# Single instructions of 1024 columns over pairs of PSUM banks, in a macaron RWKV kernel

### What is the reference?

```python
def attn(x):                      # RWKV block; H = 256, key is 4H wide
    h = layer_norm(x, ln1_g, ln1_b); hh = time_shift(h)
    k = (h * tm_mk + hh * (1 - tm_mk)) @ Wk.T      # v, r likewise
    wkv = _wkv_run(k, v, tm_first, tm_decay)       # one step, no history
    x = x + sigmoid(r) * wkv @ Wo.T
    h = layer_norm(x, ln2_g, ln2_b); hh = time_shift(h)
    kk = (h * cm_mk + hh * (1 - cm_mk)) @ Wkey.T
    kv = silu(kk) @ Wval.T
    return x + sigmoid((h * cm_mr + hh * (1 - cm_mr)) @ Wcr.T) * kv

def ffn(x):                       # 8 experts of 176, top 2, bf16; one shared expert in f32
    shared = sigmoid(x @ sg.T) * (x @ su.T) @ sd.T
    routed = sum over experts of comb * ((sigmoid(x @ wg.T) * (x @ wu.T)) @ wd.T)
    return x + shared + routed

x = x + 0.5 * ffn(layernorm(x))
x = x + attn(layernorm(x))
x = x + 0.5 * ffn(layernorm(x))
```

### What does the change do?

The eight PSUM banks become one tensor, and the ring is numbered so that the two sides of a step are neighbouring banks. Then pairs of instructions over the two halves or sides become one of 1024 columns: the copies and splits of the activations, the sigmoid of r, both exponentials, the products of the wkv part, the rounding and splitting of the inputs of k, v and key, and all four steps of the key layer's silu. Each merged instruction waits for both halves of its input, and gives its count for both halves when it ends; the counts themselves stay. In the order of the engines, what stood between the two halves moves behind or ahead of the merged one. The matmuls, the expert steps, the mixes and the key part (L921) stay. The core of the diff:

```diff
-        bank = [ctx.enter_context(nc.psum_tensor(f"bank{n}", [P, S], f32)) for n in range(8)]
+        banks = ctx.enter_context(nc.psum_tensor("banks", [P, 8, S], f32))
+        bank = [banks[:, n, :] for n in range(8)]
         OUT, TR = 4, 6
 
         def ring_bank(n, side):
-            return bank[2 * side + n % 2]
+            return bank[2 * (n % 2) + side]
+
+        def ring_pair(n):
+            return banks[:, 2 * (n % 2):2 * (n % 2) + 2, :]
...
             def r_over_b(b):
 
-                for k in range(KH):
-                    pool.wait_ge(e2_ready, 4 * b + 2 * k + 2)
-                    g.tensor_tensor(e2_inv[:, k, :], e2_inv[:, k, :], sig_r[:, k, :], ALU.mult).then_inc(gain_ready, 1)
+                pool.wait_ge(e2_ready, 2 * b + 2)
+                g.tensor_tensor(e2_inv[:, :, :], e2_inv[:, :, :], sig_r[:, :, :], ALU.mult).then_inc(gain_ready, KH)
...
+            def copy_hi(j):
+
+                act.wait_ge(transposed, KH * (LN_OF_PASS[j] + 1))
+                a(actT_hi[:, j % 2, :, :], banks[:, TR:TR + KH, :], ACT.Copy).then_inc(actT_copied, KH)
...
-                for k in range(KH):
-                    act.wait_ge(dve_read_ring, dve_reads(n) - KH + k + 1)
-                    a(e2[:, k, :], ww_rel[:, k, :], ACT.Exp).then_inc(e2_ready, 1)
-                    a(e2_inv[:, k, :], ww_rel[:, k, :], ACT.Exp, scale=-1.0).then_inc(e2_ready, 1)
+                act.wait_ge(dve_read_ring, dve_reads(n))
+                a(e2[:, :, :], ww_rel[:, :, :], ACT.Exp).then_inc(e2_ready, 1)
+                a(e2_inv[:, :, :], ww_rel[:, :, :], ACT.Exp, scale=-1.0).then_inc(e2_ready, 1)
...
             def key(b, i):
                 n = STEP["key", b, i]
                 if (b, i) > (0, 0):
 
                     act.wait_ge(silu_lo_ready, b * MC + 2 * i)
-                for side in range(2):
-                    m = 2 * i + side
-                    filled(n, side)
-                    a(sig_key[:, m % 2, :], ring_bank(n, side)[:, :], ACT.Sigmoid).then_inc(act_read_ring, 1)
-                for side in range(2):
-                    m = 2 * i + side
-
-                    act.wait_ge(dve_read_ring, dve_reads(n) - 1 + side)
-                    a(silu_hi[:, m % SLOTS, :], sig_key[:, side, :], ACT.Copy).then_inc(silu_hi_ready, 1)
+                filled(n, 1)
+                a(sig_key, ring_pair(n), ACT.Sigmoid).then_inc(act_read_ring, 2)
+                act.wait_ge(dve_read_ring, dve_reads(n))
+                a(silu_hi[:, 2 * i % SLOTS:2 * i % SLOTS + 2, :], sig_key, ACT.Copy).then_inc(silu_hi_ready, 2)
...
             def wkv_part(b):
 
                 n = STEP["v", b, 0]
-                for k in range(KH):
-                    filled(n, k)
-                    dve.wait_ge(e2_ready, 4 * b + 2 * k + 1)
-                    v.tensor_tensor(e2[:, k, :], e2[:, k, :], ring_bank(n, k)[:, :], ALU.mult).then_inc(dve_read_ring, 1)
-
-            def rwkv_part(b, chunks=range(KH)):
-
-                n = STEP["v", b, 0]
-                for k in chunks:
-                    dve.wait_ge(dve_read_ring, dve_reads(n) - KH + k + 1)
-                    dve.wait_ge(gain_ready, KH * b + k + 1)
-                    v.tensor_tensor(rwkv[:, k, :], e2[:, k, :], e2_inv[:, k, :], ALU.mult).then_inc(rwkv_ready, 1)
+                filled(n, 1)
+                dve.wait_ge(e2_ready, 2 * b + 1)
+                v.tensor_tensor(e2[:, :, :], e2[:, :, :], ring_pair(n), ALU.mult).then_inc(dve_read_ring, 2)
+
+            def rwkv_part(b):
+
+                dve.wait_ge(dve_read_ring, dve_reads(STEP["v", b, 0]))
+                dve.wait_ge(gain_ready, KH * (b + 1))
+                v.tensor_tensor(rwkv[:, :, :], e2[:, :, :], e2_inv[:, :, :], ALU.mult).then_inc(rwkv_ready, KH)
...
             def key_silu(b, i, split=True):
                 n = STEP["key", b, i]
-                for side in range(2):
-                    m = 2 * i + side
-                    dve.wait_ge(act_read_ring, act_reads(n) - 1 + side)
-
-                    b0, i0 = (b, i - SLOTS // 2) if i >= SLOTS // 2 else (b - 1, i + SLOTS // 2)
-                    if b0 >= 0 and i0 == MC // 2 - 1:
-                        dve.wait_ge(val_made, 2 * b0 + 2)
-                    elif b0 >= 0:
-                        dve.wait_ge(val_step, (MC // 2 - 1) * b0 + i0 + 1)
-                    v.tensor_tensor(sig_key[:, side, :], sig_key[:, side, :], ring_bank(n, side)[:, :],
-                                    ALU.mult).then_inc(dve_read_ring, 1)
+                dve.wait_ge(act_read_ring, act_reads(n))
+
+                b0, i0 = (b, i - SLOTS // 2) if i >= SLOTS // 2 else (b - 1, i + SLOTS // 2)
+                if b0 >= 0 and i0 == MC // 2 - 1:
+                    dve.wait_ge(val_made, 2 * b0 + 2)
+                elif b0 >= 0:
+                    dve.wait_ge(val_step, (MC // 2 - 1) * b0 + i0 + 1)
+                v.tensor_tensor(sig_key, sig_key, ring_pair(n), ALU.mult).then_inc(dve_read_ring, 2)
                 if split:
                     split_silu(b, i)
 
             def split_silu(b, i):
-                for side in range(2):
-                    m = 2 * i + side
-                    dve.wait_ge(silu_hi_ready, b * MC + m + 1)
-                    v.tensor_tensor(silu_lo[:, m % SLOTS, :], sig_key[:, side, :],
-                                    silu_hi[:, m % SLOTS, :].bitcast(f32), ALU.subtract).then_inc(silu_lo_ready, 1)
+                slots = slice(2 * i % SLOTS, 2 * i % SLOTS + 2)
+                dve.wait_ge(silu_hi_ready, b * MC + 2 * i + 2)
+                v.tensor_tensor(silu_lo[:, slots, :], sig_key, silu_hi[:, slots, :].bitcast(f32),
+                                ALU.subtract).then_inc(silu_lo_ready, 2)
...
-            rwkv_part(0, [0])
             expert(1, 8)
-            rwkv_part(0, [1])
+            rwkv_part(0)
             experts(1, 9, EC)
```

More of the change, by code:

```diff
@@ L478, in copy_actT, with copy_bf @@
                     a(actT_bf[:, j % 2, k, :], bank[TR + k][:, :], ACT.Copy).then_inc(actT_bf_ready, 1)
-                for k in range(KH):
[L480 to L490, removed]
+                a(actT_hi[:, j % 2, :, :], banks[:, TR:TR + KH, :], ACT.Copy).then_inc(actT_copied, KH)
+            def copy_hi(j):
+                act.wait_ge(transposed, KH * (LN_OF_PASS[j] + 1))
+                a(actT_hi[:, j % 2, :, :], banks[:, TR:TR + KH, :], ACT.Copy).then_inc(actT_copied, KH)
+            def copy_bf(j):
+                act.wait_ge(actT_lo_ready, KH * (j + 1))
+                a(actT_bf[:, j % 2, :, :], banks[:, TR:TR + KH, :], ACT.Copy).then_inc(actT_bf_ready, KH)
             def copy_hT(i, gain, offset, chunks=range(KH)):
@@ L561, in r_sigmoid @@
                     act.wait_ge(gain_ready, KH * b)
-                for k in range(KH):
-                    filled(n, k)
-                    a(sig_r[:, k, :], ring_bank(n, k)[:, :], ACT.Sigmoid).then_inc(act_read_ring, 1)
+                filled(n, 1)
+                a(sig_r[:, :, :], ring_pair(n), ACT.Sigmoid).then_inc(act_read_ring, 2)
             def load_exp_table(b):
@@ L590, in round_kv_in @@
                     act.wait_ge(val_step, 1)
-                for k in range(KH):
-                    act.wait_ge(mixed_ready, 6 * b + KH * (w + 1) + k + 1)
-                    a(kv_in_hi[b][w][:, k, :], mixed[:, w + 1, k, :], ACT.Copy).then_inc(kv_in_hi_ready, 1)
+                act.wait_ge(mixed_ready, 6 * b + KH * (w + 2))
+                a(kv_in_hi[b][w], mixed[:, w + 1, :, :], ACT.Copy).then_inc(kv_in_hi_ready, KH)
             def round_key_in(b):
-                for k in range(KH):
-                    act.wait_ge(key_in_ready, KH * b + k + 1)
-                    a(actT_hi[:, b, k, :], key_in[:, k, :], ACT.Copy).then_inc(key_in_hi_ready, 1)
+                act.wait_ge(key_in_ready, KH * (b + 1))
+                a(actT_hi[:, b, :, :], key_in[:, :, :], ACT.Copy).then_inc(key_in_hi_ready, KH)
             def key(b, i):
@@ L648, in _ @@
             expert(0, 6)
[L649 to L652, removed]
+            copy_hi(1)
+            experts(0, 7, 9)
             round_shared(0, 1)
-            copy_bf(1, 0)
+            copy_bf(1)
             expert(0, 9)
-            copy_bf(1, 1)
             shared(1, 0)
@@ L713, in _ @@
             experts(2, 3, 6)
[L714 to L721, removed]
+            copy_hi(3)
+            experts(2, 6, 8)
+            copy_bf(3)
+            experts(2, 8, 10)
             shared(3, 0)
@@ L777, in inner_offset, with split_actT @@
                                        ALU.mult, ALU.mult).then_inc(offset_ready, 1)
-            def split_actT(j, chunks=range(KH)):
-                for k in chunks:
-                    dve.wait_ge(actT_copied, KH * j + k + 1)
-                    v.tensor_tensor(actT_lo[:, j % 2, k, :], bank[TR + k][:, :],
-                                    actT_hi[:, j % 2, k, :].bitcast(f32), ALU.subtract).then_inc(actT_lo_ready, 1)
+            def split_actT(j):
+                dve.wait_ge(actT_copied, KH * (j + 1))
```

(33 more changed lines are left out.)

### Where does the old version spend its time?

How to read it: one execution, slowest core, us unless ns; L and a number is a source line. 1 busy time by engine, 2 the same in 40 slices (tenths; PEclk the granted TensorE clock), 3 DMA queues, 4 the chain that set the end, 5 groups by cost and what they waited for, 6 DMA issues and landing times.

```text
span 218.7 us, 2980 instructions
## 1 busy us (share of the span) xinstructions
PE 193.9 (89%) x1030; PEld 134.4 (61%) x1030; DVE 180.8 (83%) x348; ACT 108.3 (50%) x189; POOL 61.8 (28%) x61
## 2 busy tenths in 40 slices
PE   7688299993989899999999999999995689999993
PEld 2345156771435478889677898888981245873572
DVE  3688998999899998959967998698779978978921
ACT  2569168721458912356496352707754456316500
POOL 3535400299910402170004112270045630000000
PEclk9999889998599999999999999999999969999998
DMA  6996290000000000000000000000000000011002
GB/s 179 299 301 139 82 352 1 1 0 0 0 3 0 0 0 4 0 0 0 0 3 0 0 3 0 1 0 4 0 0 1 0 0 3 0 48 48 4 21 75
DMA packets 4479, 8.62 MB, mean 39 GB/s; under 512 B 624, under 2 KB 2800, under 8 KB 4208
## 3 DMA queue, kind: packets, MB, share of 16 engines
q1 hardware_dynamic: 3312, 6.16, 7.8%
q0 software_dynamic: 720, 2.16, 5.0%
q10 hardware_dynamic: 432, 0.11, 0.2%
HBM read 9.55 MB, written 1.05 MB: 48 GB/s over the span
## 4 chain that ended last, share of the span: by engine, by line
PE 55%; DVE 23%; issue 10%; ACT 7%; DMA 3%; POOL 1%; SPq 0%; DVEq 0%
PE bank L1239 16%; PE bank L1250 8%; PE bank L1291 7%; PE bank L1367 6%; DVE inner L835 4%; PE bank L1287 4%; PE bank L1324 3%; PE bank L1309 3%; PE bank L1336 3%; DMA sig_r<-in_shared_gu 3%; DVE normed L766 3%; PE bank L1211 3%; ACT sig_bf L534 2%; DVE silu_lo L987 1%; DVE beats L818 1%
## 5 line engine op out<-in xcount | busy, mean ns | idle before, releaser
L1250 PE MATMUL bank<-actT_bf,expert_gu 128*128 128x512 bf16 x176 | 46.9, 411 | 7.2 <-DVE inner L835 3.9
L1250 PEld LDWEIGHTS bank<-actT_bf,expert_gu 128*128 128x128 bf16 x176 | 16.9, 104 | 32.4 <-issue 10.2
L534 ACT ACTIVATE sig_bf<-bank 128x512 bf16<-128x512 f32 x44 | 26.2, 598 | 20.2 <-PE bank L1250 13.0
L835 DVE TENSOR_TENSOR inner<-sig_bf,bank 128x512 bf16<-128x512 bf16 x44 | 29.6, 681 | 5.2 <-ACT sig_bf L534 3.3
L351 POOL TENSOR_TENSOR rstd<-var_eps,minus_half 128x2 f32<-128x2 f32 x16 | 12.0, 750 | 41.5 <-DVE var_eps L760 32.4
L1291 PE MATMUL bank<-expert_down,inner 128*128 128x256 bf16 x176 | 22.3, 274 | 0.4 <-DVE inner L858 0.4
L1291 PEld LDWEIGHTS bank<-expert_down,inner 128*128 128x128 bf16 x176 | 15.8, 98 | 4.6 <-DVE inner L858 0.9
L1367 PE MATMUL bank<-val_hi,silu_hi 128*128 128x256 f32 x64 | 18.2, 284 | 0.0
L1367 PE MATMUL bank<-val_lo,silu_hi 128*128 128x256 f32 x64 | 17.9, 280 | 0.0
L1367 PE MATMUL bank<-val_hi,silu_lo 128*128 128x256 f32 x64 | 17.9, 279 | 0.0
L766 DVE TENSOR_SCALAR normed<-X,mv,rstd 128x256 f32<-128x256 f32 x32 | 16.4, 561 | 0.8 <-POOL rstd L351 0.8
(11 more groups left out here) (133 smaller groups left out, 435.3 us busy)
## 6 DMA issues: line engine op xcount, KB each, us to landing
expert_gu<-in_expert_gu POOLq DMA_DIRECT2D x3, 384.0 KB, 7.1
mixed<-in_key SPq DMA_DIRECT2D x1, 1024.0 KB, 8.5
mixed<-in_val SPq DMA_DIRECT2D x1, 1024.0 KB, 4.9
result<-X SPq DMA_DIRECT2D x4, 256.0 KB, 2.1
expert_down<-in_expert_down POOLq DMA_DIRECT2D x1, 704.0 KB, 12.3
X<-in_x SPq DMA_DIRECT2D x2, 256.0 KB, 3.5
X<-in_x SPq DMA_DIRECT2D x1, 512.0 KB, 8.2
ww_rel<-in_rkv SPq DMA_DIRECT2D x1, 512.0 KB, 6.7
```

What stands on the lines that cost most here:

```text
L534: a(sig_bf[:, n % 2, :], ring_bank(n, 0)[:, :], ACT.Sigmoid).then_inc(act_read_ring, 1)
L835: v.tensor_tensor(inner[:, c, :], sig_bf[:, n % 2, :], ring_bank(n, 1)[:, :], ALU.mult).then_inc(dve_read_ring, 1)
L1250: last = mm(ring_bank(n, side)[:, :], expert_gu[:, c, side, k, :], actT_bf[:, j % 2, k, :], start=(k == 0), stop=(k == KH - 1))
```

### What were the times without the change?

| | before |
|---|---|
| median of 3 runs | 220.27 us (219.25 to 221.02) |
| profiled execution | 220.53 us, span 218.7 us, mean granted TensorE clock 0.965 |
| TensorE matmul busy | 193.9 us (89%) |
| VectorE busy | 180.8 us (83%), 348 instructions |
| ScalarE busy | 108.3 us (50%), 189 instructions |
| GpSimd busy | 61.8 us (28%) |
| chain that ended last | PE 55%, DVE 23%, issue 10%, ACT 7%, DMA 3% |

### Did it help?

Run time went up by 8.6%.

The changed kernel took 239.08 us (median of 4 runs, 238.73 to 241.16) against 220.13 us: a ratio of 1.0857, with a 95% interval of 1.0809 to 1.0905. That is 19 us slower. The changed kernel's profiled span is 236.7 us with a granted clock of 0.957, against 218.7 us and 0.965.

What follows compares the result with a forecast made beforehand. In the RWKV block it took TensorE to set the pace, with VectorE close behind. It summed 220.3 - 2 (merging) + 5 (key steps) + 2 (wkv part) to about 225 us, 220.5 to 230 in 8 of 10 cases.

Steps and rivals of the forecast that it cites:

- TensorE sets the pace and VectorE runs close behind, so a late silu_lo soon delays TensorE: RWKV block: TensorE hardly waits, value starts 0.16 us after silu_lo, so delaying silu_lo or rwkv soon delays TensorE.
- the 0.16 us: RWKV block: value was said to start 0.16 us after the silu_lo it needs.
- A key step takes 4.65 us from its matmuls to silu_lo, against 3.1: Key steps: four merged instructions run strictly in turn, 1.1 + 1.2 + 1.15 + 1.2 = 4.65 us, against about 3.1 before.
- The 9 us of VectorE's idle time for the rounding: Key steps: VectorE idles some 1.15 us for the rounding in each of 8 steps, 9 us in all.
- In about half of the key steps the delay reaches the end, +5 us: Key steps whose silu_lo TensorE or the following layer norm waits for, about half: lost overlap adds 5 us.
- The other pairs counted as saving only: Merged pairs outside key steps and wkv part: no cost term, only 0.1 to 0.16 us saved per VectorE pair.
- The wkv part costs 2 us, by the GpSimd product, in both batches: Wkv part: GpSimd product no longer overlaps the second exponential, rwkv about 1.5 us later per batch, first partly covered: +2 us.
- Merging saves 3 to 4 us of VectorE time, 2 us of it at the end: Some 28 VectorE pairs save 0.1 to 0.16 us each, 3 to 4 us, about half on the path: -2 us.
- the rival of the prediction: VectorE limited by busy time, other queued work fills gaps: about 218 us; faster by over 1% had chance 0.12.

### Why the direction was right and the size was not

The main cause of the 19 us is lost overlap between the two halves: a merged instruction waits for both halves of its input and releases both when it ends, so that stages on different engines run in single file. Most of it is in the key layer: with its four stages alone merged the kernel took 232.75 us, against 220.49 us for the kernel before on the same chip, +12.3 us. It is the joined waits and not the wide instructions: with 512-column instructions that only wait as the merged ones do, it took 235.37 us. It isn't the PSUM banks either: with their new numbering alone it took 220.3 us.

In the key layer the joined waits cost in two ways. TensorE waits, and behind such waits its granted clock falls to the lower level, so that the next matmuls are slower. In the trace with the key steps alone merged TensorE is idle 8.1 us more than with the numbering alone and busy 6.6 us more with the same matmuls. About 4 of the 6.6 us are `value` matmuls behind waits of 2.1 to 2.3 us, which start 0.21 us apart instead of 0.12. No run holds the clock at one level, so what the waits cost by themselves stays an estimate from these two numbers.

The three groups of merged pairs, each alone on the kernel before: key steps +12.3 us, inputs (activation copies and splits, deltas, k, v and key inputs) +7.2 us, wkv part +1.9 us. That is 21.4 us for 19.0 measured together, a difference that is about as large as the noise of the sum. Clear of noise is that the key steps cost 12.3 us alone and give back only 9.3 us when they are put back into halves in the changed kernel (229.83 us). The clock is a likely part of this: in the changed kernel only some 17 `value` matmuls ran at the lower clock, about 1.6 us, against 42 with the key steps alone merged. Per pair merged the costs are unequal (32, 26 and 12 pairs: 0.38, 0.28 and 0.16 us), so they don't go by the number of instructions.

The steps of the prediction:

- **TensorE sets the pace and VectorE runs close behind, so a late silu_lo soon delays TensorE**: right. TensorE's waits for silu_lo are 7.4 us in the changed kernel. One reading was loose: the 0.16 us that it took as the time from silu_lo to the `value` matmuls is TensorE's idle time before a weight load.
- **A key step takes 4.65 us from its matmuls to silu_lo, against 3.1**: right in kind, slightly short. It measured 4.9 us. The lone instructions were as estimated (1.22 us on VectorE, 1.03 to 1.06 on ScalarE); the chain shows about 0.1 us more at each of the hand-offs between the engines. The 9 us of VectorE's idle time for the rounding were right as well: 8.8.
- **In about half of the key steps the delay reaches the end, +5 us**: this is the step that failed. It measured +12.3 alone, +9.3 on top of the other merges. The prediction priced the silu_lo's that TensorE or the next layer norm waits for directly. With the key steps alone merged TensorE's waits for silu_lo are 6.2 us in five places, not far from that price. What it put at nothing came on top. TensorE's waits for the normed activations rose from 2.5 to 4.4 us: VectorE takes its instructions in order, so the norms that stand behind a wait for the rounding come late too. And TensorE was busy 6.6 us more at the lower clock, about 4 us of it right behind the waits. `sig_key`, one buffer, also ties neighbouring steps together: their silu_lo's started 3.35 us apart before (148.56 and 151.91 us) and 4.9 us apart after (162.82 and 167.72 us).
- **The other pairs counted as saving only**: this term was missing. Merged alone, the inputs cost 7.2 us by the same mechanism: rounding and subtraction of the key input stand in file (2.5 us of waiting instead of 0.1), and expert steps wait longer for their sigmoids (7.3 us instead of 3.3), some of them behind longer ScalarE instructions. The clock is no likely cause here: at 28 to 36 us it was lower (0.79 against 0.91), but so it was with the key steps alone merged (0.82), and over the whole span it was 0.970 against 0.965 in the kernel before.
- **The wkv part costs 2 us, by the GpSimd product, in both batches**: the size was right, +1.9 us alone, and the cause half right. In the second batch the product of `rwkv` waited 1.4 us for GpSimd's 2.40 us product. In the first it did not wait for GpSimd, and the 0.9 us lost there have no shown cause, so the good agreement is partly luck.
- **Merging saves 3 to 4 us of VectorE time, 2 us of it at the end**: the saving is real and was larger, 5.4 us of busy time. The prediction counted some 28 pairs on VectorE where there are 34, and 2.0 of the 5.4 us are in the product of `rwkv`, whose halves had taken up to 1.67 us. It didn't show as time, as VectorE idled 23.4 us more. With the same joined waits, the eight key steps of 1024 columns were 2.6 us faster by the medians than those of 512 (232.75 and 235.37 us); the intervals of the two overlap, so this size is rough.

So the rival of the prediction, that VectorE is limited by its busy time and merging gives 218 us, falls: it was 5.4 us less busy and the kernel 19 us slower.

The Trainium skill, page "VectorE: DVE Perf Modes", section on the TRN2 errata, says that a large tile pays the fixed latency of an instruction once and many small ones pay it each, and gives (N + 151) / 0.96 ns for an f32 `tensor_tensor`: an estimate by that page of 691 ns for 512 and 1224 ns for 1024 columns. The traces agree: the product of the key layer took 682 ns, the subtraction 689 (median), and merged they took 1216 and 1226 ns. But where two halves stood back to back they took only 1.27 to 1.30 us together, so there merging saves 0.05 to 0.08 us and not the 0.14 to 0.15 us of two lone ones.

### What carries over to other kernels?

Merging two halves saves a fixed cost, here 0.05 to 0.15 us a pair on VectorE, and joins their waits. In a chain that passes between two engines it lengthens each pass: here from 3.1 to 4.9 us over four stages. Merge where both halves are ready anyway and nobody waits for the first; keep halves where another engine works on one while this one makes the other. To price it, do not stop at the results that TensorE waits for directly: add the work that stands behind the new waits on an engine that takes its work in order, and what TensorE's matmuls lose if the clock falls behind a wait. And count every merged pair as a possible new wait, not the heaviest chain only.

### What did the runs show of the hardware?

- One PSUM tensor over all banks, with the two sides of a step on neighbouring banks, costs nothing measurable: a ratio of 0.9991 (0.9963 to 1.002), though TensorE fills one bank beside the one that is read.
- On VectorE an instruction that reads two banks is as fast as one of the same width that reads SBUF (the on-chip memory outside PSUM) alone: the product of 1024 columns took 1216 ns, the subtraction from SBUF 1226 ns. On GpSimd the merged product took 2371 ns against 2 x 1281.
- A hand-off between ScalarE and VectorE took 0.09 to 0.10 us in the chain of the merged key steps: the sigmoid that began at 100.24 us and took 1.03 us was followed by the product at 101.37 us. With instructions of 512 columns it took 0.02 to 0.03 us, also where they wait for both sides: the sigmoids ended at 99.81 us and the product began at 99.84. Why the merged ones take longer to start is open.
- With the key steps alone merged TensorE's granted clock fell from 1.00 to 0.50 three times at or within a microsecond after TensorE had stood idle for 2.1 to 2.3 us, and stayed there for 3 to 4 us. The changed kernel shows this once, behind a wait of 2.28 us; another of its waits, of 2.27 us, was followed by no fall.
